# Products of ones in TensorE's waits, from the end of the feed-forward stage to the first step of the last stage

**Trace summary.** The page is one execution under the profiler, slowest core; times in us unless marked ns, Lnnn a source line. Parts: engine busy times, 40 slices in busy tenths (PEclk is TensorE's granted clock), DMA queues, the critical chain, the costliest instruction groups (busy, mean ns, idle before and its releaser), DMA issues. The chain is left out here.

```text
span 643.1 us, 13468 instructions; the slowest of 8 cores (639.7 to 643.1 us)
## 1 busy us (share of the span) xinstructions
PE 487.2 (76%) x4835; PEld 416.9 (65%) x4835; DVE 467.4 (73%) x1095; ACT 422.5 (66%) x747; POOL 173.5 (27%) x225
## 2 busy tenths in 40 slices
PE   2748998889999999889964999978810017688884
PEld 2736887778888887767744999967600017356662
DVE  4626798988787878666654674599998975687962
ACT  4325877777878787776632554699996965277560
POOL 2313236676667767212230000000000002060000
PEclk9786999999999999999995999999965559659996
DMA  5799878877776756613346000010051026577000
GB/s 152 150 195 168 211 154 192 206 157 170 138 164 134 172 114 158 135 43 91 90 100 203 13 1 0 1 42 2 0 118 55 0 34 118 97 124 138 8 8 13
DMA packets 48108, 65.42 MB, mean 102 GB/s; under 512 B 15494, under 2 KB 44523, under 8 KB 46091
## 3 DMA queue, kind: packets, MB, share of 16 engines
q1 hardware_dynamic: 46555, 63.29, 45.3%
q10 hardware_dynamic: 1488, 1.29, 0.7%
HBM read 46.57 MB, written 17.95 MB: 100 GB/s over the span
## 5 line engine op out<-in xcount | busy, mean ns | idle before, releaser
L933 DVE TENSOR_REDUCE b_S<-b_S 100x8 f32<-100x800 f32 x64 | 63.7, 995 | 28.5 <-PE b_S L548 28.5
L745 ACT CAST b_qs<-b_ST 16x400 bf16<-16x400 f32 x128 | 55.8, 482 | 41.2 <-PE b_ST L575 40.5
L73 PE MATMUL c_P<-up,late 128*128 128x400 f32 x288 | 56.5, 349 | 9.5 <-ACT up L1219 9.5
L754 ACT ACTIVATE b_p<-b_ST 100x400 f32<-100x400 f32 x128 | 57.2, 499 | 5.3 <-PE b_ST L548 4.5
L73 PEld LDWEIGHTS c_P<-up,late 128*128 128x128 f32 x288 | 51.3, 188 | 14.5 <-ACT up L1219 10.4
L1926 POOL TENSOR_TENSOR h_rstd<-h_ve,neg_half 100x1 f32<-100x1 f32 x4 | 2.6, 642 | 205.7 <-DVE h_ve L109 205.7
L73 PE MATMUL c_P<-up,w_gate_high 128*128 128x400 f32 x192 | 52.2, 354 | 4.4 <-DVE up L1300 4.4
L545 PE MATMUL b_S<-b_pad_rhs,ones_ident 101*100 101x400 bf16 x128 | 44.1, 345 | 8.8 <-issue 8.8
L1091 POOL TENSOR_TENSOR b_rstd<-b_ve,neg_half 100x1 f32<-100x1 f32 x32 | 17.8, 557 | 112.0 <-DVE b_ve L994 112.0
L548 PEld LDWEIGHTS b_S<-b_ks,b_qs 96*100 96x100 bf16 x512 | 43.5, 130 | 6.3
L548 PEld LDWEIGHTS b_ST<-b_qs,b_ks 112*100 112x100 bf16 x512 | 43.0, 128 | 6.3
(11 more groups left out here) (329 smaller groups left out, 1581.5 us busy)
## 6 DMA issues: line engine op xcount, KB each, us to landing
b_qs<-scratch_q SPq DMA_DIRECT2D x16, 400.0 KB, 8.1
scratch_k<-b_kp SPq DMA_DIRECT2D x8, 600.0 KB, 6.3
b_ks<-scratch_k SPq DMA_DIRECT2D x8, 600.0 KB, 7.5
scratch_q<-b_qp SPq DMA_DIRECT2D x7, 600.0 KB, 4.1
b_ks<-scratch_k SPq DMA_DIRECT2D x8, 400.0 KB, 8.9
b_qs<-scratch_q SPq DMA_DIRECT2D x16, 200.0 KB, 5.4
scratch_xn1T<-xnT SPq DMA_DIRECT2D x28, 100.0 KB
up<-scratch_xn1T SPq DMA_DIRECT2D x7, 400.0 KB, 7.5
```

Source lines behind the costliest of these rows:

```text
L73: last = nc.tensor.matmul(out, left[a](c), right[b](c), start=(n == 0), stop=(n == len(terms) - 1))
L745: nc.scalar.copy(qs[t // G % 2][STACK:ROWS, HALF * h + 4 * b:HALF * h + 4 * b + 4, t % G * T:(t % G + 1) * T], ST[(4 * t + 2 * h) % len(ST ...
L754: nc.scalar.activation(p[r][:, :, :].rearrange("p j n -> p (j n)"), ST[n % len(ST)][0:T, 0:4 * T], ACT.Exp).then_inc(p_ready, 1)
L933: dve.tensor_reduce(top.rearrange("p (a j) -> p a j", a=2), SC[:, :, 0:4 * T].rearrange("p a (j n) -> p a j n", n=T), AX_X, ALU.max)\
```

**Starting point.**

- time, median of 3 runs: 647.35 us (645.31 to 650.35)
- span of the profiled execution, slowest core: 643.1 us
- spans of the 8 cores: 639.7 to 643.1 us
- busy: TensorE / VectorE / ScalarE: 487.2 / 467.4 / 422.5 us
- last product of maxima in stage 2 (idle 35.43 us before it): at 523.27 us
- down projection, sequence 0, first product: at 528.76 us
- twelve query products of sequence 0: 537.23 to 538.58 us
- twelve query products of sequence 3: 556.02 to 558.59 us

**Computes.**

```python
x = x + tanh(g_xattn[0]) * L0_xattn(layernorm(x), ctx, ctx, ...)   # 16 heads, causal
x = x + tanh(g_ffn[0])   * L0_ffn(layernorm(x), ...)
x = x + tanh(g_xattn[1]) * L1_xattn(layernorm(x), ctx, ...)        # 16 heads, relative bias
x = x + tanh(g_ffn[1])   * (layernorm(x) @ sign(weight).T)
# x: (32, 100, 256), ctx: (32, 361, 256)

def L0_ffn(x, w_gate, w_up, w_down):     # act_qdq: scale by the largest |x| of the WHOLE tensor, round to 16 bits
    x = act_qdq(x)
    up, gate = act_qdq(x @ dq(w_up).T), act_qdq(x @ dq(w_gate).T)
    gate = act_qdq(gate * fixed_qdq_u16(sigmoid(gate)))
    o = act_qdq(gate * up)
    return o @ dq(w_down).T
```

**Patch.**

`stream_ones` multiplies `ones_ident` (101 x 100) by rows of itself, into 400 columns of a PSUM bank; no instruction reads what it writes before it is written anew. It is called with n = 20 and n = 6 in stage 2, and in stage 3 with 8 before the first down projection, 3 after each transpose, 5 before the last transpose, one after each second score of sequence 0, 3 before the last queries, and one in each of the 8 parts of step 0.

```diff
@@ -72,6 +72,14 @@
     for n, (c, a, b) in enumerate(terms):
         last = nc.tensor.matmul(out, left[a](c), right[b](c), start=(n == 0), stop=(n == len(terms) - 1))
     return last
+
+
+def stream_ones(nc, out, ones, n):
+
+    width = out.shape[-1] // T
+    row = ones[:, :].rearrange("p (a n) -> p a n", a=1).to_broadcast([T + 1, width, T])
+    for _ in range(n):
+        nc.tensor.matmul(out, ones[:, :], row, start=True, stop=True, skip_group_check=True)
 
 
 def transpose(nc, out, in_, ident):
@@ -1203,7 +1211,10 @@
                             split_product(nc, P_[:, j % BANKS, 0:GT], parts,
                                           [lambda c, a=a: xq(group(phase, t), a)[:, c, :] for a in range(2)], C).then_inc(mm, 1)
                 spread(2, 2, 4)
+                pe.wait_ge(o_ready, CH - 6)
+                stream_ones(nc, P_[0:T, BANKS + 1, 0:GT], keep["ones_ident"], 20)
                 spread(3, 4, 5)
+                stream_ones(nc, P_[0:T, BANKS + 1, 0:GT], keep["ones_ident"], 6)
 
             @block.scalar
             def _(act):
@@ -1534,6 +1545,7 @@
                     for c in range(C):
                         last = transpose(nc, XT[t % 2][:, c, :], rows[:, c * 128:(c + 1) * 128], keep["ident"][0:T, 0:T])
                     last.then_inc(rowsT_mm, 1)
+                    stream_ones(nc, SC[0][:, 0:4 * T], keep["ones_ident"], 3)
 
                 def queries(t):
                     pe.wait_ge(w_low, 1)
@@ -1546,6 +1558,7 @@
                             [lambda c, a=a: r[t % 2][a][:, c, :] for a in range(2)], C)
                     last.then_inc(q_mm, 1)
 
+                stream_ones(nc, SC[0][:, 0:4 * T], keep["ones_ident"], 8)
                 down(0)
                 down(1)
                 for t in range(OWN - 1):
@@ -1553,6 +1566,7 @@
                     queries(t)
                     if t + 2 < OWN:
                         down(t + 2)
+                stream_ones(nc, SC[0][:, 0:4 * T], keep["ones_ident"], 5)
                 turn(OWN - 1)
 
                 def scores(t, u, k, h, j):
@@ -1656,6 +1670,9 @@
                             if t == SLOTS - 2:
                                 pe.wait_ge(selected3, 2)
                             shifted(*after[0:2], 0, 0)
+                        if t == 0:
+                            pe.wait_ge(q_rest, OWN)
+                            stream_ones(nc, M_[0:T, 0:4 * T], keep["ones_ident"], 1)
                         if i == 0 and behind:
                             pe.wait_ge(signed, 1)
                             product(xnT, xnT_ready, w1["sign"], t - 2, f_mm)
@@ -1676,13 +1693,21 @@
                             weighted_v(t, u, k, 2, 2 * t + (3 if ahead else 2))
                         if i == 7 and tail:
                             turn_rows(xn, xn_ready, t - 1, xnT_mm)
+                pe.wait_ge(zeroed, 1)
                 for j in range(HALF):
                     scores(0, 0, 0, 0, j)
+                    if j % 2:
+                        stream_ones(nc, OP[0:T, 0:4 * T], keep["ones_ident"], 1)
+                stream_ones(nc, OP[0:T, 0:4 * T], keep["ones_ident"], 3)
                 queries(OWN - 1)
                 pe.wait_ge(zeroed, 4)
                 turn_minus(0, 0)
                 for j in range(HALF):
                     scores(0, 0, 0, 1, j)
+                    if j == 3:
+                        pe.wait_ge(m_ready, 1)
+                    if j > 2 and j % 2:
+                        stream_ones(nc, OP[0:T, 0:4 * T], keep["ones_ident"], 1)
                 pe.wait_ge(selected0, 4)
                 shifted(0, 0, 0, 0)
                 for t in range(4):
```

**Effect.** Change in run time: +0.61%.

| | before | after |
|---|---|---|
| time, median | 647.23 us (10 runs) | 650.89 us (10 runs) |
| ratio to before, 95% interval | | 1.0061 (1.0038 to 1.0083) |
| mean span of a core over timed runs | 641.5 us | 645.8 us |
| spans of the 8 cores, profiled run | 639.7 to 643.1 us | 642.2 to 651.9 us |
| product of maxima to the end of the span, mean of 8 cores | 120.18 us | 123.48 us |

The change made the kernel slower by 0.61%. The mean span of before is that of the 26 runs that the first four experiments were compared with. The last line of the table is the surest measure of the changed part. It runs on each core from the last product of maxima in stage 2 to the end of its span, and so leaves out what the cores differ by ahead of it.

The account below looks back on a forecast made before the run. No engine full; chained TensorE products mostly at clock 0.50 from 482 to 581 us. Gains 1.4 + 1.4 + 1.2 + 2.5 = 6.5 us, less 0.5 for fills and clock dips: 6 off 647.35, 641.4 us, range 637.5 to 646.5.

Parts of the forecast that it names:

- The down projection: Before step 0: TensorE kept busy from about 514 us gives a high clock from the first product, 1.4 us off.
- Scores and queries: Before step 0, at the high clock: 1.4 us off over seven pairs of scores, 1.2 us off the last queries.
- Step 0: 18.6 us against an average 14.5 for the next three at full clock; 2.5 of the 4.1 us booked as gain.
- The way to the other side: Clock falls among scores; step 0's eight fills add 2.6 us, stage boundary 0.6; only 1.4 us won, 649 us.

Follow-up runs that it names:

- the first four experiments: Changed kernel without the wait and its three fills, 1.0035; kernel before with the wait alone, 1.0039; changed kernel with wait behind last score, 1.0043; before with 34 early fills, 1.0040.

**Why the prediction was wrong.**

The forecast was 641.4 us, 0.9% faster; the kernel took 650.89 us against 647.23, 0.6% slower, outside the range.

**The main cause was not in the sum: the added wait.** The fills among the second eight scores write into the PSUM bank that also holds the turned maxima, the row of negated score maxima that ScalarE still has to read, and the change puts a wait for ScalarE's copy of them (`m_ready`) ahead of these fills. The prediction said that the change adds products and moves nothing else, and did not look at the waits that came with them. That wait also held the last four of the eight scores. TensorE stood idle for 2.30 us there, until VectorE's remainder of the queries and two copies of ScalarE were through. With the wait put into the kernel before and no fill at all, the time from the last maxima to the end grew by 3.06 us (120.18 to 123.24), of 3.30 us for the whole change (2.6 without one core whose clock stayed low for longer), and the kernel took 1.0039 (1.0008 to 1.0070) of the time before. 0.9 us of it came indirectly: held back by the wait, a VectorE instruction of 0.17 us (`h_minus`) now began inside a cast of GpSimd and took 1.10 us; in the changed kernel it took 0.77. With the wait and its three fills behind the last score and every fill kept, the stretch was back at 120.15 us, and the mean span of a core at 642.1 us instead of 645.8.

**A second, smaller cause: the fills ahead of the down projection.** These are 20 in the wait for the last maxima of the feed-forward stage, 6 behind those maxima and 8 at the start of the last stage. The prediction held that nearly all fills stand where TensorE waits anyway. With the 6 and the 8 alone, the kernel was slower by 0.55% (1.0023 to 1.0086). They held the first down projection by 0.33 us, and the clock that they had raised fell again among the products behind it, for some 14 us on two cores. With the 20 in front of them the profiled run lost 0.43 us in the stretch instead of 1.66. Over the timed runs that was made up only in part: the mean span of a core was 1.3 us above before's, against 2.2 us with the 14 alone, and the ratio 1.0040 (1.0018 to 1.0063). With the 20 alone it was 0.9991 (0.9963 to 1.0020), and with the wait, its three fills and all 34 early fills taken out of the changed kernel 1.0000 (0.9974 to 1.0026): the two causes together hold the whole loss. What stays open is why the slowest core loses more than the stretch shows: with the wait behind the last score the kernel still took 1.0043 (1.0020 to 1.0065) of the time before, with a stretch as long as before's. There the slowest core's span lay 4.1 us above the mean of its run, over the timed runs, and 2.4 us in the kernel before.

**The down projection: 1.4 us forecast, 0.5 won and lost again.** The forecast took 1.4 us off, for a clock that would be high from the first product. It was not: in the changed kernel it fell in the idle time ahead of the last maxima, or right behind them, and rose again only 7 to 10 us after them. VectorE's wait fell from 1.43 to 0.61 us, and the first transpose came 0.5 us earlier (12.54 to 12.05). By the last transpose the gain was gone (26.83 to 27.04), because on five of eight cores the clock dipped for 3 to 7 us in between, where it had dipped for 3 to 4 us on four.

**Scores and queries: 2.6 us forecast, nothing won.** On five of eight cores the first eight scores did go faster, a pair in 1.14 us instead of 1.33, but fills behind the last transpose put off the first of them by 0.7 us, mean of 8 cores. On seven of eight cores the clock had fallen again before the last queries, which took 2.58 us on core 0 (562.02 to 564.60), as long as before (2.57); on the eighth they took 1.76. First turned maxima: 36.47 us against 35.99.

**Step 0: 2.5 us forecast, 0.2 us lost on core 7** (18.57 to 18.81 us). The difference that the 2.5 us were taken from, 4.1 us between step 0 and an average of 14.5 for the three steps behind it, was itself too large. The fourth step has no scores of a successor to take, and its rows end with its last pair, after 12.0 us. The second and third took 15.90 and 15.64 us on core 7, so that step 0 stands out by 2.7 to 2.9 us. In the changed kernel the clock was high for the last 7 us of step 0. Yet the next step could not begin, since ScalarE had still to write a selection row, 1.39 us, and to place the maxima, 0.82 us; TensorE waited 1.35 us for that. With the step's fills alone the clock rose earlier too, low for 49.6 of 80 us instead of 55.7, and the end came at 120.18 us, as before: on three cores the clock fell again in the next step, which took 17.1 us there and 16.1 on the other five. The prediction had named ScalarE as nearly full there, and still booked most of the difference to the clock.

**The way to the other side** was a clock that falls again among the scores, with fills that add 2.6 us to step 0, at 649 us. The size was near, but by luck. The clock did fall there on seven of eight cores, yet the eight fills of step 0 alone left the time as it was (ratio 0.9990, 0.9951 to 1.0030), and the wait that cost most stood in neither sum.

**What to carry to other kernels.**

Read a change that only adds idle work first for the waits that come with it: here a wait ahead of products that nobody reads also held four scores behind it, for 2.30 us. Before booking a faster clock as time, look at which engine ends each wait at the low clock; here, with the wait behind the last score, the clock was low for 40.4 us instead of 55.7 and the stretch took 120.15 us instead of 120.18. On core 1 of that kernel nearly all of TensorE's waits from 535 to 640 us ended on VectorE or ScalarE, ten of them (3.2 us) on VectorE's maxima. Filling just the gap ahead of a burst can be worse than leaving it, when the clock that it raises falls inside the burst: 14 fills just ahead of the down projections cost 0.55%.

**What the runs showed of the hardware.**

The granted clock had two levels in these rows, 0.50 and 1.00, with values between them only where a window holds a change. The Trainium skill, "TensorE: Matmul & The Clock Gate", section "What's actually happening", says that the clock gate passes either half of the pulses or all of them, 1.2 or 2.4 GHz, and nothing in between. The trace agrees.

The six fills at the low clock took 2.21 us; less the last one's 0.54 us that is 0.334 us from one to the next. By the rule of the same page of the Trainium skill, section "Back-to-back issue gap", the columns over 1.2 in ns at the low clock, 400 columns would take 0.333 us, an estimate. The trace agrees.

Not expected: the clock fell with no long idle time before it, and stayed low while TensorE was busy. On core 3 with the 6 and 8 fills it fell at about 534.0 us, after it had been high for about 7 us. From 530 to 534 us TensorE was busy for 2.19 of 4 us, and its longest waits were 0.90 and 0.91 us. It then stayed at 0.50 until 547.6 us, although TensorE was busy for 3.46 and 3.67 us of two windows of 4 us.

The other surprise is not of TensorE: VectorE's `h_minus`, 0.17 us long in the kernel before, took 1.10 us when it began inside a cast of GpSimd (kernel before with the added wait alone) and ended with that cast. Why it did is not shown.

Cores of one run also differ: in the kernel before, four cores kept the high clock for some 17 us in the down projections, and four, whose clock had risen about 1 us earlier, dipped after 6 or 7 us and came 1.1 to 1.2 us later to the last transpose. The section "What's actually happening" of the same page of the Trainium skill says that one kernel can have different numbers of slow matmuls from one run to the next; here the cores of a single run show it.
